# A linear-attention scan over pairs of tokens instead of single tokens

## The chip, the cores and the metric

One Trainium2 chip, all 8 NeuronCores, each with half a sequence of a batch of four. The metric is the device time in microseconds of the slowest core. The engines that matter: TensorE (matmuls), VectorE and GpSimd (elementwise work), ScalarE (copies and activations). VectorE and ScalarE reach both memories, SBUF and PSUM; GpSimd works in SBUF, TensorE writes to PSUM.

## What is computed

A block of feed-forward, attention, feed-forward on x of 4 x 256 x 256, each with a layer norm in front and a residual sum behind. The feed-forward is a mixture of 16 experts with a shared one. The attention is a recurrence over time per head (16 heads of 16 channels), and the change concerns only that:

```python
def step(S, inp):
    r_t, k_t, v_t = inp
    kv = k_t[..., :, None] * v_t[..., None, :]
    o = jnp.einsum('bhi,bhij->bhj', r_t, S + u[None, :, :, None] * kv)
    S = w[None, :, :, None] * S + kv
    return (S, o)
```

Here w is the decay of each key channel, exp(-exp(time_decay)), u is time_first. Then o is gated, projected by Wo and normalised.

## The kernel before, in words

Each core computes 128 tokens of one sequence. The cores with the second half also need the state that the first half leaves; they build it by one matmul of decayed keys and values (prefix_project, prefix_state, mask_state, other_sums). The 128 own tokens go through a true scan.

The stage is laid out with key channels on partitions: 256 channels are two groups (K = 2) of 128, ordered so that a partition holds channel i of head h. The state has a second index j (the value channel, D = 16), and these 16 are taken two at a time (UB = 2) in 8 batches (BATCHES). For batch b:

- TensorE, spread_v(b): two matmuls per unit with 0/1 matrices copy the value rows of channel j to all partitions, split in a high and a low part, into a PSUM bank of 512 columns (2 units x 2 groups x 128 tokens). Three banks take turns (VB).
- VectorE, outer(b) (L1022): the bank times the keys ks, in place in PSUM, 512 elements per partition. The keys lie one token late (ks has a zero in front), as do v_hi and v_lo, so that the scan gives the state before the token.
- VectorE, scan(b) (L1030): tensor_tensor_scan, state = decay * state + kv over 512 elements, decay_t from SBUF (zero at each row's first token, so that four rows can go in one instruction), kv from PSUM, the state to SBUF, in two buffers. The last two batches (SPLIT_AT = 6) are scanned unit by unit, 256 elements each.
- GpSimd (L471, L476): state times r_t, to SBUF, into one of three buffers (RS). The very last unit is done by VectorE, last_times_r (L1067).
- TensorE, sum_heads(g) (L1303): sums over the partitions of a head for two batches at a time, into the bank Y[0]. At its end gate_sums (L1039) on VectorE multiplies with the gate, and the projection by Wo and the second feed-forward follow.

Each engine has one hand-written order. VectorE: outer(b+1), scan(b), and between them, behind scans 1, 3 and 4, one piece of 256 elements each (prefix_keys, mask_state, own_values). GpSimd: the product of batch b, and behind batches 0, 1, 2 and 4 one other product of 256 elements (L481 for the g inputs, L485, L489, L493). TensorE: spread_v(b+2) ahead of what else belongs to batch b, with the g projection (L1253) in b = 1 ahead of spread_v(4). Waits: outer(b) for the bank, scan(b) for outer(b) and for GpSimd's product b-2 (whose state buffer it takes), GpSimd's product b for scan(b), spread_v(b) for scan(b-3), whose bank it takes.

The term of the token itself (u * r * k summed over a head, times v) is made apart: `own`, L485, own_sums, own_values, other_sums. ScalarE brings the projections from PSUM to SBUF: v_hi (L675), v_t (L677), ks (L679), r_t (L682).

In the first feed-forward, VectorE makes the low parts of the weights (w_lo, L782, both inputs in SBUF) while GpSimd scales by the routing weights (L427).

Of the kernel before, what the change touches and what calls it, by code (L numbers as in the profile page):

```python
# [21 lines left out]
F32 = mybir.dt.float32  # L22
F32R = mybir.dt.float32r
# [20 lines left out]
TILES = SHARED_TILES + ROUTED_TILES  # L44
CHUNK = (3, 4, 4, 4, 4, 4, 2)
# [40 lines left out]
UB = 2  # L86
BATCHES = D // UB
# [45 lines left out]
def macaron(nc, x_d, w_d, aw_d, c_d, decay_rows_d, times_d, out_d):  # L133
    ctx = ExitStack()
    with ctx:
# [51 lines left out]
        assert NR * WIDE <= 2 * UB * K * P + 2 * UB * K * P  # L187
# [3 lines left out]
        ks = in_raw((K, P + 1))  # L191
        v_hi, v_lo = sb("v_hi", [P, K, P + 1], F32R), sb("v_lo", [P, K, P + 1], F32R)
# [54 lines left out]
        decay_t = sb("decay_t", [P, UB * K, P])  # L247
# [21 lines left out]
        products.append(sil[:, 0, :].rearrange("p (u t) -> p u t", u=UB * K))  # L269
# [25 lines left out]
        def by_unit(part):  # L295
            return part.rearrange("p (u k) t -> p u k t", k=K)

# [38 lines left out]
        rs_last = sem("rs_last")  # L336
# [56 lines left out]
        def _(pool):  # L393
# [12 lines left out]
            for part in (v_hi, v_lo):  # L406
                nc.gpsimd.memset(part[:, :, 0:1].bitcast(F32), 0.0).then_inc(pads_set, 1)
# [39 lines left out]
            pool.wait_ge(decay_done, 1)  # L447
            for k in range(K):
                part = decay_t[:, k::K, :]
                nc.gpsimd.tensor_scalar(part, part, decay[:, k:k + 1], None, ALU.mult).then_inc(dt_done, 1)  # L450

            nc.gpsimd.memset(ks[:, :, 0:1], 0.0).then_inc(pads_set, 1)
# [12 lines left out]
            pool.wait_ge(r_out, 1)  # L465
            for b in range(BATCHES):
                pool.wait_ge(scan_done, b + 1)
                if b >= RS:
                    pool.wait_ge(sum_done, sums_of(b - RS))
                if b < SPLIT_AT:  # L470
                    nc.gpsimd.tensor_tensor(by_unit(rs(b)), by_unit(state[:, b % 2]), all_units(r_t[:]),  # L471
                                            ALU.mult).then_inc(rs_done, 1)
                else:
                    for u in range(units_of_pool(b)):
                        pool.wait_ge(scan_done, SPLIT_AT + (b - SPLIT_AT) * UB + u + 1)
                        nc.gpsimd.tensor_tensor(by_unit(rs(b))[:, u], by_unit(state[:, b % 2])[:, u], r_t[:],  # L476
                                                ALU.mult).then_inc(rs_done, 1)
# [22 lines left out]
        def _(act):  # L500
# [79 lines left out]
            def decays():  # L580
# [4 lines left out]
                nc.scalar.activation(lam_neg[:], lam[:], ACT.Copy, scale=-1.0).then_inc(lam_done, 1)  # L585
                nc.scalar.activation(decay[:], lam[:], ACT.Exp, scale=-1.0).then_inc(decay_done, 1)
# [143 lines left out]
        def _(dve):  # L730
# [293 lines left out]
            def scan(b, first, units):  # L1024

                dve.wait_ge(kv_done, b + 1)
                if b >= 2:
                    dve.wait_ge(rs_done, b - 1)
                part, cols = slice(first * K, (first + units) * K), slice(first * K * P, (first + units) * K * P)
# [3 lines left out]
                    values_of(b)[:, cols], 0.0, ALU.mult, ALU.add).then_inc(scan_done, 1)  # L1033
# [472 lines left out]
```

## Time and profile before

| | us |
|---|---|
| median of 3 runs | 129.08 (128.81 to 129.4) |
| the profiled execution | 129.41 |
| its span, slowest core (core 1) | 127.3 |
| spans of the 8 cores | 125.2 to 127.3 |
| first feed-forward, roughly | 0 to 66 |
| projections and scan stage | 69 to 91 |
| second feed-forward | 95 to 127 |

A row of the timeline gives start, duration, engine, line, operation and output<-inputs. A merged row ("x4") gives the time from the first start to the last end. Names of tiles that are cut from a larger buffer appear under its name: `raw` stands for state, ks, own and the products, `G` and `T` for the PSUM banks of the outer products. Durations of neighbours on one engine overlap by some 0.1 us; the distance of two starts is what an instruction costs in a row.

### The profile page before, as it was taken

Reading aid. Unit: us, or ns where it says so; the run is one execution under the profiler, and the core shown is the slowest. Engines: PE = TensorE matmul, PEld = TensorE weight load, DVE = VectorE, ACT = ScalarE, POOL = GpSimd, SP = SyncE. Lnnn points to the kernel's source line nnn. Section 1 sums busy time; section 2 is a strip of 40 time slices with the busy share of each in tenths; the row PEclk is TensorE's granted clock in tenths of the full one; section 3 lists DMA queues with packets and bytes.
Section 4 is the critical chain, followed back from the end, with each engine's and each line's share of the span. In section 5 each row is a group of like instructions: output and inputs, shape, how many; then the busy total and the mean of one; then the engine's idle time right before and its main releaser. Section 6 shows DMA issues by size and latency. Waiting matters only on the chain.

```text
span 127.3 us, 2365 instructions; the slowest of 8 cores (125.2 to 127.3 us)
## 1 busy us (share of the span) xinstructions
PE 117.0 (92%) x860; PEld 107.1 (84%) x860; DVE 85.7 (67%) x180; ACT 66.4 (52%) x124; POOL 44.8 (35%) x54
## 2 busy tenths in 40 slices
PE   5983999999999999998998996998899999999991
PEld 5873999999999999998987895765589888998991
DVE  0675799876967776667877899999467763440451
ACT  4455558196666466857395589916027324132330
POOL 4010000157055326433398437979200042133100
PEclk9999599999999999999999999999999999999999
DMA  3899981786567536796000000000000000000001
GB/s 95 197 277 279 310 296 19 208 256 176 148 157 232 214 88 171 180 276 277 8 0 0 0 0 0 8 0 3 0 0 0 5 0 0 0 0 0 5 0 41
DMA packets 4187, 12.50 MB, mean 98 GB/s; under 512 B 592, under 2 KB 1232, under 8 KB 4048
## 3 DMA queue, kind: packets, MB, share of 16 engines
q1 hardware_dynamic: 3888, 12.19, 32.6%
q10 hardware_dynamic: 288, 0.16, 0.4%
q8 instruction: 7, 0.11, 0.4%
q14 instruction: 4, 0.03, 0.1%
HBM read 12.22 MB, written 0.13 MB: 97 GB/s over the span
## 4 chain that ended last, share of the span: by engine, by line
PE 41%; issue 18%; POOL 14%; DVE 10%; ACT 7%; DMA 7%; SPq 1%; POOLq 0%; DVEq 0%
POOL sil L427 12%; DMA raw<-in_w 7%; PE G L1194 5%; PE U L1194 5%; PE Y L1129 4%; PE Y L1131 3%; PE Y L1130 3%; PE G L1198 2%; PE U L1198 2%; DVE raw L1030 2%; PE T L1210 2%; ACT L506 2%; PE U L1129 2%; PE U L1131 2%; PE U L1130 2%
## 5 line engine op out<-in xcount | busy, mean ns | idle before, releaser
L427 POOL TENSOR_TENSOR sil<-sil,cb 128x512 f32<-128x512 f32 (+1 forms) x11 | 16.9, 1542 | 39.4 <-ACT sil L561 21.7
L782 DVE TENSOR_TENSOR w_lo<-raw,w_hi 128x1024 fp32r<-128x1024 f32 (+2 forms) x21 | 22.9, 1104 | 2.7 <-ACT w_hi L553 2.7
L1129 PE MATMUL Y<-w_hi,turned_sb 128*128 128x256 f32 x75 | 21.7, 290 | 0.8 <-DVE w_lo L782 0.4
L1130 PE MATMUL Y<-w_hi,turned_sb 128*128 128x256 f32 x75 | 20.9, 279 | 0.0
L1131 PE MATMUL Y<-w_lo,turned_sb 128*128 128x256 f32 x75 | 20.9, 279 | 0.0
L553 ACT CAST w_hi<-raw 128x1024 fp32r<-128x1024 f32 (+2 forms) x20 | 19.0, 973 | 2.8 <-DMA raw<-in_w 2.8
L578 ACT CAST turned_sb<-T 128x512 fp32r<-128x512 f32 (+2 forms) x21 | 11.3, 540 | 11.5 <-PE T L1210 8.3
L803 DVE TENSOR_TENSOR T<-sil,U 128x512 f32<-128x512 f32 (+1 forms) x14 | 8.9, 638 | 10.2 <-POOL sil L427 10.0
L1129 PEld LDWEIGHTS Y<-w_hi,turned_sb 128*128 128x128 f32 x75 | 14.2, 189 | 1.4 <-issue 0.9
L1129 PE MATMUL U<-h_hi,w_hi 128*128 128x256 f32 x50 | 14.9, 298 | 0.0
L1130 PE MATMUL U<-h_hi,w_lo 128*128 128x256 f32 x50 | 14.6, 293 | 0.0
L1131 PE MATMUL U<-h_lo,w_hi 128*128 128x256 f32 x50 | 14.6, 292 | 0.0
L427 POOL TENSOR_TENSOR sil<-sil,comb 128x512 f32<-128x512 f32 (+1 forms) x5 | 5.4, 1077 | 25.9 <-ACT sil L564 25.9
L833 DVE TENSOR_TENSOR turned_sb<-T,turned_sb 128x512 fp32r<-128x512 f32 (+2 forms) x21 | 13.2, 629 | 1.9 <-ACT turned_sb L578 1.8
L561 ACT ACTIVATE sil<-G 128x512 f32<-128x512 f32 (+1 forms) x14 | 7.8, 555 | 12.5 <-PE G L1131 12.5
L1130 PEld LDWEIGHTS Y<-w_hi,turned_sb 128*128 128x128 f32 x75 | 14.1, 188 | 0.0
L1131 PEld LDWEIGHTS Y<-w_lo,turned_sb 128*128 128x128 f32 x75 | 14.1, 188 | 0.0
L806 DVE SCALAR_TENSOR_TENSOR raw<-U,rstd,sil 128x512 f32<-128x512 f32 (+2 forms) x7 | 4.9, 694 | 12.2 <-POOL sil L427 11.4
L1129 PE MATMUL G<-h_hi,w_hi 128*128 128x256 f32 x44 | 12.3, 280 | 0.0
L1131 PE MATMUL G<-h_lo,w_hi 128*128 128x256 f32 x44 | 12.2, 278 | 0.0
L1130 PE MATMUL G<-h_hi,w_lo 128*128 128x256 f32 x44 | 12.2, 278 | 0.0
L1129 PEld LDWEIGHTS U<-h_hi,w_hi 128*128 128x128 f32 x50 | 10.1, 202 | 0.1
(203 smaller groups left out, 271.7 us busy)
## 6 DMA issues: line engine op xcount, KB each, us to landing
raw<-in_w SPq DMA_DIRECT2D x15, 512.0 KB, 5.2
aw<-in_aw SPq DMA_DIRECT2D x1, 1280.0 KB, 10.7
raw<-in_w SPq DMA_DIRECT2D x3, 384.0 KB, 6.9
raw<-in_w SPq DMA_DIRECT2D x3, 256.0 KB, 3.4
cst<-in_consts SPq DMA_DIRECT2D x1, 514.5 KB, 7.6
x<-in_x ACTq DMA_DIRECT2D x1, 128.0 KB, 3.4
x<-in_x SPq DMA_DIRECT2D x1, 128.0 KB, 3.2
power_t<-in_decay_rows SPq DMA_DIRECT2D x1, 128.0 KB, 7.5
```

What stands on the lines that cost most here:

```text
L427: nc.gpsimd.tensor_tensor(by, by, weight, ALU.mult).then_inc(scaled_done, 1)
L553: nc.scalar.copy(piece(w_hi, i), raw[:, i % RAW, 0:n]).then_inc(hi_done, 1)
L561: nc.scalar.activation(sil[:, s % SR, 0:n], G[s % 2][:, 0:n], ACT.Silu).then_inc(sil_done, 1)
L578: nc.scalar.copy(it_hi[:, s % TR, 0:n], src).then_inc(it_hi_done, 1)
L782: nc.vector.tensor_tensor(piece(w_lo, i), raw[:, i % RAW, 0:n], piece(w_hi, i).bitcast(F32), ALU.subtract).then_inc(lo_done, 1)
L803: nc.vector.tensor_tensor(inter_of(s), sil[:, s % SR, 0:n], U[s % 2][:, 0:n], ALU.mult).then_inc(inter_done, 1)
L833: nc.vector.tensor_tensor(it_lo[:, s % TR, 0:n], src, it_hi[:, s % TR, 0:n].bitcast(F32), ALU.subtract).then_inc(it_lo_done, 1)
L1129: nc.tensor.matmul(out, m_h, w_h, start=first, stop=False)
L1130: nc.tensor.matmul(out, m_l, w_h, start=False, stop=False)
L1131: return nc.tensor.matmul(out, m_h, w_l, start=False, stop=last)
L1194: nc.tensor.matmul(out, h_hi[:, k, 0:P], columns(part, c, gu)[:, k, :], start=(k == 0 and part is w_hi), stop=False)
L1198: mm = nc.tensor.matmul(out, h_lo[:, k, 0:P], columns(w_hi, c, gu)[:, k, :], start=False, stop=(k == K - 1))
```

## The change

The scan goes over 64 pairs of tokens. For an even token t = 2i the state before it is S(i); over a pair it becomes w^2 S(i) + w kv(2i) + kv(2i+1). The state before the odd token is w S(i) + kv(2i). So:

- the keys are stored as kk[even] = w * k and kk[odd] = k, one plane each, shifted by a pair; the outer product multiplies the bank (tokens in order) with them, writes to SBUF, even and odd tokens to two planes (kv), and a new instruction, pair_up, adds the planes to pair_kv
- the scan takes pair_kv with the squared decay, 256 elements instead of 512 (128 when split)
- GpSimd's product reads each state element twice, for the even and the odd token; r_t holds w * r at odd tokens
- what an odd token gets from its even neighbour, (sum over the head of r(2i+1) k(2i)) v(2i), is a new term: r_odd, one product on GpSimd, one matmul in own_sums, one product on VectorE, one matmul in other_sums
- ScalarE's one copy of the keys becomes four instructions (kk odd, kk even twice, keys for the own term), that of r becomes four; v_t comes behind the keys
- spread_v(b) waits for outer(b-3) instead of scan(b-3); outer(b) waits for pair_up(b-1), since kv has one buffer
- the third product buffer moves from sil to the used weights of v; kv takes its place

```diff
-        state = in_raw((2, UB * K, P))
+        state, pair_kv = (in_raw((2, UB * K, PAIR_T)) for _ in range(2))
-        ks = in_raw((K, P + 1))
+        kk, keys = in_raw((2, K, PAIR_T)), in_raw((K, P))
+        r_odd = sb("r_odd", [P, K, PAIR_T])[:]
-        decay_t = sb("decay_t", [P, UB * K, P])
+        decay_t = sb("decay_t", [P, UB * K, PAIR_T])
+        kv = sil[:, 0, :].rearrange("p (a u i) -> p a u i", a=2, u=UB * K)
...
+        def both_tokens(part, u):
+            return by_unit(part)[:, u].unsqueeze(3).broadcast_to([P, K, PAIR_T, 2])
...
-                    nc.gpsimd.tensor_tensor(by_unit(rs(b)), by_unit(state[:, b % 2]), all_units(r_t[:]),
-                                            ALU.mult).then_inc(rs_done, 1)
+                    nc.gpsimd.tensor_tensor(rs(b).rearrange("p (u k) (i a) -> p u (k i) a", k=K, a=2),
+                                            state[:, b % 2].rearrange("p (u k) i -> p u (k i)", k=K).unsqueeze(
+                                                3).broadcast_to([P, UB, K * PAIR_T, 2]),
+                                            r_t[:].rearrange("p k (i a) -> p (k i) a", a=2).unsqueeze(1).broadcast_to(
+                                                [P, UB, K * PAIR_T, 2]), ALU.mult).then_inc(rs_done, 1)
...
+                    pool.wait_ge(k_all, 1)
+                    nc.gpsimd.tensor_tensor(own, own, keys, ALU.mult).then_inc(ruk_done, 1)
+                    nc.gpsimd.tensor_tensor(r_odd, r_odd, keys[:, :, 0::2], ALU.mult).then_inc(ruk_done, 1)
...
-            nc.scalar.copy(ks[:, :, 1:P + 1], by_k(half(U[1], 0))).then_inc(k_out, 1)
+            nc.scalar.copy(kk[:, odd, :, 1:], by_k(half(U[1], 0))[:, :, 1:P - 2:2]).then_inc(k_out, 1)
+            act.wait_ge(decay_done, 2)
+            for k in range(K):
+                nc.scalar.activation(kk[:, even, k, 1:], by_k(half(U[1], 0))[:, k, 0:P - 2:2], ACT.Copy,
+                                     scale=decay[:, k:k + 1]).then_inc(k_out, 1)
+            nc.scalar.copy(keys, by_k(half(U[1], 0))).then_inc(k_all, 1)
...
-            nc.scalar.copy(r_t[:], by_k(half(T[1], 0))).then_inc(r_out, 1)
+            nc.scalar.copy(r_t[:, :, 0::2], by_k(half(T[1], 0))[:, :, 0::2]).then_inc(r_out, 1)
+            for k in range(K):
+                nc.scalar.activation(r_t[:, k, 1::2], by_k(half(T[1], 0))[:, k, 1::2], ACT.Copy,
+                                     scale=decay[:, k:k + 1]).then_inc(r_out, 1)
+            nc.scalar.copy(r_odd, by_k(half(T[1], 0))[:, :, 1::2]).then_inc(r_out, 1)
...
-                bank = values_of(b).rearrange("p (u k t) -> p u k t", u=UB, k=K)
-                nc.vector.tensor_tensor(bank, all_units(ks[:, :, 0:P]), bank, ALU.mult).then_inc(kv_done, 1)
+                bank = values_of(b).rearrange("p (u i a) -> p u i a", u=UB, a=2)
+                two = kk.rearrange("p a k i -> p (k i) a")
+                if b:
+                    dve.wait_ge(pair_done, b)
+                nc.vector.tensor_tensor(kv.rearrange("p a (u k) i -> p u (k i) a", k=K),
+                                        two.unsqueeze(1).broadcast_to([P, UB, K * PAIR_T, 2]), bank,
+                                        ALU.mult).then_inc(kv_done, 1)
+            def pair_up(b):
+                dve.wait_ge(kv_done, b + 1)
+                if b >= 2:
+                    dve.wait_ge(scan_done, b - 1 if b - 2 < SPLIT_AT else SPLIT_AT + (b - 1 - SPLIT_AT) * UB)
+                nc.vector.tensor_tensor(pair_kv[:, b % 2], kv[:, 0], kv[:, 1], ALU.add).then_inc(pair_done, 1)
...
-                    values_of(b)[:, cols], 0.0, ALU.mult, ALU.add).then_inc(scan_done, 1)
+                    pair_kv[:, b % 2, part].rearrange("p u t -> p (u t)"), 0.0, ALU.mult, ALU.add).then_inc(scan_done, 1)
...
+                nc.vector.tensor_tensor(r_odd, Y[1][:, C:C + K * PAIR_T].rearrange("p (k i) -> p k i", k=K),
+                                        v_t[:, :, 0::2], ALU.mult).then_inc(own_done, 1)
...
             outer(0)
+            pair_up(0)
+            outer(1)
             scan(0, 0, UB)
-            outer(1)
+            pair_up(1)
             for b in range(1, SPLIT_AT):
                 outer(b + 1)
                 scan(b, 0, UB)
+                pair_up(b + 1)
                 for work in between.get(b, ()):
                     work()
             outer(BATCHES - 1)
+            pair_up(BATCHES - 1)
...
             def spread_v(b):
                 if b >= len(VB):
-                    pe.wait_ge(scan_done, b - len(VB) + 1)
+                    pe.wait_ge(kv_done, b - len(VB) + 1)
```

## Rows read from the trace of the kernel before

**Rows 1.** The page, part 1: busy time, share of the span, instructions.
```profile
PE 117.0 (92%) x860; PEld 107.1 (84%) x860; DVE 85.7 (67%) x180; ACT 66.4 (52%) x124; POOL 44.8 (35%) x54
```

**Rows 2.** Busy time by stretch: length, each engine's busy us, clock, DMA.
```profile
74.00:89.30 15.30, 13.58 (x102) 10.34 (x101) 15.10 (x22) 10.52 (x24) 12.51 (x14) 1.00 0.01 2
```

**Rows 3.** The timeline of VectorE in the scan stage.
```profile
73.96 0.69 DVE L1022 TENSOR_TENSOR G<-raw,G 128x512 f32<-128x512 f32 x1
74.69 1.22 DVE L1030 TENSOR_TENSOR_SCAN raw<-decay_t,G 128x512 f32<-128x512 f32 x1
75.82 0.67 DVE L1022 TENSOR_TENSOR G<-raw,G 128x512 f32<-128x512 f32 x1
...
80.51 0.69 DVE L1022 TENSOR_TENSOR G<-raw,G 128x512 f32<-128x512 f32 x1 [0.17 <-PE G L1288]
...
84.28 0.40 DVE L1060 TENSOR_TENSOR raw<-Y,cb 128x256 f32<-128x256 f32 x1
84.59 0.69 DVE L1022 TENSOR_TENSOR G<-raw,G 128x512 f32<-128x512 f32 x1
85.19 1.21 DVE L1030 TENSOR_TENSOR_SCAN raw<-decay_t,T 128x512 f32<-128x512 f32 x1
...
86.90 2.41 DVE L1030 TENSOR_TENSOR_SCAN raw<-decay_t,G 128x256 f32<-128x256 f32 x4
89.35 0.78 DVE L1067 TENSOR_TENSOR raw<-raw,r_t 128x256 f32<-128x256 f32 x1
```

**Rows 4.** The chain that ended last: start, us, what.
```profile
85.28 1.14 DVE raw L1030
86.48 1.28 POOL sil L471
...
90.83 0.44 DVE raw L1039
```

**Rows 5.** The timeline of VectorE at 70 us.
```profile
70.35 0.43 DVE L1006 TENSOR_TENSOR raw<-raw 128x256 f32<-128x256 f32 x1 [1.04 <-ACT raw L662]
```

**Rows 6.** The timeline of ScalarE.
```profile
67.72 0.29 ACT L514 ACTIVATE sd<-mv,eps 128x1 f32<-128x1 f32 x1 [0.71 <-DVE mv L751]
...
73.17 0.38 ACT L679 COPY raw<-U 128x256 f32<-128x256 f32 x1
...
74.66 0.37 ACT L682 COPY r_t<-T 128x256 f32<-128x256 f32 x1 [0.52 <-PE T L1253]
```

**Rows 7.** The timeline of GpSimd in the scan stage.
```profile
76.05 1.28 POOL L471 TENSOR_TENSOR raw<-raw,r_t 128x512 f32<-128x512 f32 x1 [1.10 <-DVE raw L1030]
...
87.75 2.09 POOL L476 TENSOR_TENSOR raw<-raw,r_t 128x256 f32<-128x256 f32 x3
```

**Rows 8.** The timeline of VectorE, then GpSimd, in the first feed-forward.
```profile
34.54 1.22 DVE L782 TENSOR_TENSOR w_lo<-raw,w_hi 128x1024 fp32r<-128x1024 f32 x1
42.90 1.22 DVE L782 TENSOR_TENSOR w_lo<-raw,w_hi 128x1024 fp32r<-128x1024 f32 x1
58.84 1.22 DVE L782 TENSOR_TENSOR w_lo<-raw,w_hi 128x1024 fp32r<-128x1024 f32 x1
...
34.93 1.98 POOL L427 TENSOR_TENSOR sil<-sil,cb 128x512 f32<-128x512 f32 x1 [3.83 <-ACT sil L561]
43.79 1.48 POOL L427 TENSOR_TENSOR sil<-sil,cb 128x512 f32<-128x512 f32 x1 [2.13 <-ACT sil L561]
59.58 1.07 POOL L427 TENSOR_TENSOR sil<-sil,cb 128x256 f32<-128x256 f32 x1 [1.98 <-ACT sil L561]
```

**Rows 9.** The same in the second feed-forward.
```profile
103.13 0.69 DVE L816 TENSOR_TENSOR raw<-raw,comb 128x512 f32<-128x512 f32 x1
...
103.25 1.52 POOL L427 TENSOR_TENSOR sil<-sil,comb 128x512 f32<-128x512 f32 x1 [13.41 <-ACT sil L564]
107.53 1.08 POOL L427 TENSOR_TENSOR sil<-sil,comb 128x512 f32<-128x512 f32 x1 [2.76 <-ACT sil L564]
```

**Rows 10.** The page, part 2: TensorE's granted clock in 40 slices, in tenths.
```profile
PEclk9999599999999999999999999999999999999999
```

More of the change, by code:

```diff
@@ L44 @@
 TILES = SHARED_TILES + ROUTED_TILES
+PAIR_T = P // 2
 CHUNK = (3, 4, 4, 4, 4, 4, 2)
@@ L86 @@
 UB = 2
+K_COPIES, R_COPIES = 1 + K, 2 + K
 BATCHES = D // UB
@@ L190, in macaron @@
         xm = {"v": in_raw((K, SEQ)), "k": in_raw((K, SEQ)), "r": in_raw((K, P)), "g": in_raw((K, P))}
-        ks = in_raw((K, P + 1))
-        v_hi, v_lo = sb("v_hi", [P, K, P + 1], F32R), sb("v_lo", [P, K, P + 1], F32R)
+        kk, keys = in_raw((2, K, PAIR_T)), in_raw((K, P))
+        even, odd = range(2)
+        r_odd = sb("r_odd", [P, K, PAIR_T])[:]
+        v_hi, v_lo = sb("v_hi", [P, K, P + 2], F32R), sb("v_lo", [P, K, P + 2], F32R)
         aw = sb("aw", [P, len(MIX) + 1, K, C])
@@ L267, in macaron @@
         VB = G + [T[0]]
-        products.append(sil[:, 0, :].rearrange("p (u t) -> p u t", u=UB * K))
+        products.append(aw[:, MIX.index("v")].rearrange("p k (h t) -> p (k h) t", t=P))
+        kv = sil[:, 0, :].rearrange("p (a u i) -> p a u i", a=2, u=UB * K)
         RS = len(products)
@@ L296, in by_unit, with two_tokens @@
             return part.rearrange("p (u k) t -> p u k t", k=K)
+        def two_tokens(part):
+            return part.rearrange("p k (i a) -> p k i a", a=2)
+        def both_tokens(part, u):
+            return by_unit(part)[:, u].unsqueeze(3).broadcast_to([P, K, PAIR_T, 2])
         def half(bank, i):
@@ L406, in _ @@
             for part in (v_hi, v_lo):
-                nc.gpsimd.memset(part[:, :, 0:1].bitcast(F32), 0.0).then_inc(pads_set, 1)
+                nc.gpsimd.memset(part[:, :, 0:2].bitcast(F32), 0.0).then_inc(pads_set, 1)
             for t in range(2):
@@ L445, in _ @@
             nc.gpsimd.tensor_tensor(v_this, w_v, v_last, ALU.subtract).then_inc(v_mixed_done, 1)
-            pool.wait_ge(decay_done, 1)
+            pool.wait_ge(decay_done, 2)
             for k in range(K):
                 part = decay_t[:, k::K, :]
-                nc.gpsimd.tensor_scalar(part, part, decay[:, k:k + 1], None, ALU.mult).then_inc(dt_done, 1)
-            nc.gpsimd.memset(ks[:, :, 0:1], 0.0).then_inc(pads_set, 1)
+                nc.gpsimd.tensor_scalar(part, part, decay_two[:, k:k + 1], None, ALU.mult).then_inc(dt_done, 1)
+            nc.gpsimd.memset(kk[:, :, :, 0:1], 0.0).then_inc(pads_set, 1)
             pool.wait_ge(ha_pre, 1)
@@ L1020, in outer, with scan @@
                 dve.wait_ge(vb_done, b + 1)
-                bank = values_of(b).rearrange("p (u k t) -> p u k t", u=UB, k=K)
-                nc.vector.tensor_tensor(bank, all_units(ks[:, :, 0:P]), bank, ALU.mult).then_inc(kv_done, 1)
-            def scan(b, first, units):
+                bank = values_of(b).rearrange("p (u i a) -> p u i a", u=UB, a=2)
[6 more added lines that the diff above has]
+            def pair_up(b):
                 dve.wait_ge(kv_done, b + 1)
                 if b >= 2:
+                    dve.wait_ge(scan_done, b - 1 if b - 2 < SPLIT_AT else SPLIT_AT + (b - 1 - SPLIT_AT) * UB)
+                nc.vector.tensor_tensor(pair_kv[:, b % 2], kv[:, 0], kv[:, 1], ALU.add).then_inc(pair_done, 1)
+            def scan(b, first, units):
+                dve.wait_ge(pair_done, b + 1)
+                if b >= 2:
                     dve.wait_ge(rs_done, b - 1)
-                part, cols = slice(first * K, (first + units) * K), slice(first * K * P, (first + units) * K * P)
+                part = slice(first * K, (first + units) * K)
                 nc.vector.tensor_tensor_scan(
@@ L1313, in other_sums @@
                     nc.tensor.matmul(by_k(out)[:, k, :], sm[:, k, :], rw[:, k, :], start=False, stop=False)
-                pe.wait_ge(own_done, 1)
+                pe.wait_ge(own_done, 2)
                 for k in range(K):
                     nc.tensor.matmul(by_k(out)[:, k, :], ident, own[:, k, :], start=False, stop=False)
+                nc.tensor.matmul(by_k(out)[:, :, 1::2], ident, r_odd, start=False, stop=False)
             def prefix_state():
@@ L1330, in own_sums @@
             def own_sums():
-                pe.wait_ge(ruk_done, 1)
+                pe.wait_ge(ruk_done, 2)
                 pe.wait_ge(g_out, 1)
-                nc.tensor.matmul(half(Y[1], 0), head_ones, own, start=True,
+                nc.tensor.matmul(half(Y[1], 0), head_ones, own, start=True, stop=True)
+                nc.tensor.matmul(Y[1][:, C:C + K * PAIR_T], head_ones, r_odd, start=True,
                                  stop=True).then_inc(diag_mm, 1)
             pe.wait_ge(dt_set, 2)
-            keep_clock(U[1], decay_t[:, 0, :], WARM_START)
+            keep_clock(U[1], decay_t[:, 0:2].rearrange("p u t -> p (u t)"), WARM_START)
             pe.wait_ge(ident_set, 1)
@@ L1480 @@
     decay_rows = np.ascontiguousarray(np.broadcast_to(a["attn_time_decay"].reshape(C)[order], (P, C)))
-    times = np.ascontiguousarray(np.broadcast_to(np.arange(P, dtype=np.float32), (P, K, P)))
+    even = (np.arange(P) // 2 * 2).astype(np.float32)
+    times = np.ascontiguousarray(np.broadcast_to(even, (P, K, P)))
     maps = []
```

38 lines of the change are left out of this document (21 added, 17 removed).

## The prediction

> **What bounds the kernel now.** I read the page's shares first, then the chain that ended last, then the scan stage engine by engine. TensorE is busy 92% of the span and VectorE 67%, so on the page VectorE looks free [rows 1]. That is an average over stages. Between 74.0 and 89.3 us VectorE is busy 15.10 of 15.30 us, and nothing feeds it late but for 0.17 us [rows 2, 3]. There it alternates an outer product and a scan; the chain goes over a scan into GpSimd's product, the head sums and the gate at 90.83 [rows 4]. So this stage ends when VectorE's list ends, with GpSimd second: 12.51 of 15.30 us.
>
> One step of the list now: outer products start 0.60 us apart when nothing is waited for, a 512-element scan adds 1.13, together 1.73 us; a 256-element piece between them adds 0.32 [rows 3]. The scan takes twice the time of the outer product for as many elements. That is what the change goes for.
>
> **The change, part by part.**
> *Scan halved.* 256 elements in place of 512: the four split scans of today are that size, 2.41 us for four, 0.60 each [rows 3]. Six scans save 0.53 each, 3.2 us; four split ones go to 128 elements and save about 0.27 each, 1.1 us. Together 4.3 us.
> *Sum of pairs, new.* Eight additions of 256 elements with both inputs and the output in SBUF. The nearest row is the difference of 0.43 us on VectorE [rows 5]; 0.33 of it shows when the next instruction follows unhindered. 8 x 0.33 = 2.6 us.
> *One buffer for the outer products.* outer(b) now waits for pair_up(b-1), which mostly stands right before it. An instruction that waits for the one before starts 0.04 after its end and not 0.09 before it (73.96 + 0.69 = 74.65 to 74.69, against 84.59 + 0.69 = 85.28 to 85.19) [rows 3]: 0.13 each, five times, 0.6 us.
> *Outer product.* Still 512 elements, PSUM in, but its SBUF input and its output now change region at every element (a even, a odd), 512 and 1024 bytes apart. No row shows such a pattern. Bounds: 0.60 us, the row of the same operation, and 1.13 us, the other 512-element instruction, at twice the time per element [rows 3]. Nothing suggests that it gets cheaper. Neither row is nearer (one in the operation, neither in the pattern), so I take the middle, 0.87.
> *Odd terms.* VectorE gets one 128-element product, 0.25 us; TensorE two small matmuls, hidden in its slack here (13.58 busy of 15.30 with fillers among it [rows 2]). ScalarE gets six more short copies, some 0.25 us each by their size against the 0.37 of 256 elements: the outer product waits for three of them. Today's one copy of the keys starts at 73.17 behind that of v; without v ahead the three end near 73.7, and VectorE comes to outer(0) at 73.96 [rows 3, 6]: hidden by 0.2. The r copies end near 75.8 and not 75.04; GpSimd's first product starts at 76.05 today and waits for its first scan in any case [rows 6, 7]. The g inputs come 0.8 us later, so the g projection and spread_v(4), which stands behind it on TensorE, do too: today VectorE waits 0.17 for it [rows 3]. Alone that would cost up to 0.9; in a longer stage it is hidden.
> *Before the stage.* One more decay exponential, some 0.2 us, sits ahead of 0.71 us of idle on ScalarE [rows 6].
>
> Added up on VectorE alone: -4.3 + 2.6 + 0.6 + 0.25 = -0.85 us with the outer product unchanged, +1.3 with 0.87.
>
> *What the sum leaves out: VectorE and GpSimd in each other's way.* Today's outer product and scan have one input in SBUF and one in PSUM. Beside them each of GpSimd's 512-element products takes 1.28 us [rows 7]. The feed-forward shows another picture. The w_lo instruction has both inputs in SBUF; GpSimd's product that starts under it takes 1.98 us and ends 1.15 after w_lo ends (34.54 + 1.22 = 35.76; 34.93 + 1.98 = 36.91); another takes 1.48 and again ends 1.15 after (44.12, 45.27); a 256-element one ends 0.59 after (60.06, 60.65) [rows 8]. It looks as if GpSimd stands still until VectorE is done. It goes the other way too: last_times_r, both inputs in SBUF, takes 0.78 us for 256 elements and ends at 90.13, 0.29 after GpSimd's last product (87.75 + 2.09 = 89.84) [rows 3, 7].
>
> The change moves the scan's input from PSUM to SBUF and adds the pair sum: both then have two SBUF inputs. GpSimd's products and 16 of VectorE's instructions exclude each other; only the outer product runs beside GpSimd. The Trainium skill says the same in "SBUF — State Buffer", section "Who interferes with whom": a VectorE instruction with two SBUF inputs contends with a GpSimd instruction that reads SBUF, and whoever starts first keeps the port for its whole length. By that rule this change can't gain, though it takes elements out of the scan; the trace agrees (0.29 and 1.15 us above). That a scan behaves as a w_lo does is not shown by any row; I take it.
>
> **The sum with exclusion.** Held parts. GpSimd: six products of 512; behind VectorE 1.15, but their new form reads each state element twice in a row, and the nearest row, the weights repeated 8 times, has 1.08 in place of 1.28 and ends 0.95 after VectorE (103.25 + 1.52 = 104.77; 103.82) [rows 9]. Middle 1.05: 6.3 us. Three of 256 and four side products at 0.59: 4.1. The new 128-element one, 0.3. Together 10.7. VectorE: six scans at 0.56 (0.66 less the 0.1 that overlaps), four at 0.29, eight sums at 0.31, last_times_r 0.29: 7.3. Sum 18.0 us. From 74.7, where the first sum can start, plus 0.7 for outer(1) during which nobody holds: 93.4 as the earliest end, against 90.13 now. Where an outer product outlasts GpSimd's product, or a product waits for its scan, nobody holds. I laid the pieces in each engine's order, the one that waits longer going first: a normal round is pair sum 0.35, GpSimd 1.05 with the outer product beside it, scan 0.56, about 2.0 us in place of 1.73; a side product adds about 0.6 to its round. last_times_r then ends at 95.35 (outer 0.87 apart), 93.7 (0.60, GpSimd 0.95), 95.8 (1.13). The tail behind it (sums, gate, second feed-forward) keeps its length. So +5.2: 129.41 + 5.2 = 134.6 for the profiled execution, which lay 0.33 above the median of 129.08. Forecast 134.3, its own range 132.5 to 135.5.
>
> **The rivals.**
> *The outer product at the high end.* In "Vector Engine (DVE) Microarchitecture Reference", section "Measured stream behaviour on trn2", the Trainium skill has streams that hop at every element at nearly twice the time per element; no row here shows it. With the upper bound of 1.13 from the rows the outer product outlasts GpSimd's product in each round, which becomes 2.2 us: 95.8 to 96.1, so 135.0. Chance 0.18.
> *The scan holds nothing, only the pair sum does.* For: every contended row is a plain elementwise instruction. Then the scan runs beside GpSimd: rounds of 1.65 to 2.2 and some 0.3 at each side product: 130 to 132, say 131. Chance 0.10. No exclusion at all but an outer product of 1.13: -0.85 + 8 x 0.53 = +3.4, 132.5. Chance 0.07.
> *Not slower.* No exclusion and an outer product that stays near 0.60: VectorE's list is then 0.85 us shorter, 128.2; if spread_v(4) is late by up to 0.9, 129.1. It decides as soon as the pair sum costs its 0.33 beside a running GpSimd product. Against it stand the contended pairs of [rows 8, 9] and last_times_r. Chance 0.09.
> *TensorE's clock.* The granted clock was at half, 1.2 of 2.4 GHz, for one slice of 3.2 us early in the run [rows 10]. The longer stage has the same TensorE work in 5 us more. If the clock falls at its end, 3.2 us at half rate cost 1.6: 136. Against: seven rounds bring matmuls every 2 us. Chance 0.06.
>
> **How the numbers follow.** Forecast 0.50, the others 0.18, 0.10, 0.07, 0.09 and 0.06. Leaving out the not-slower case and half of the 131 case on one side and part of the clock case on the other gives 131.2 to 136.3. About 0.5% is what a measurement of this kernel can tell from none: faster 0.04, same 0.06, slower 0.90.
>
> **What would show it.** Right: GpSimd's products at 1.5 us and more instead of 1.28, scans of 256 well above 0.66, pair sums above 0.43, VectorE with little idle and yet a last_times_r near 95; the start of outer(0) unchanged at 74.0. Wrong: GpSimd's products undisturbed at 1.1 to 1.3 while scans run beside them; an outer product still of 0.69; waits of VectorE for vb_done, which would put the loss on TensorE's order.

## The result, and the profile after

The changed kernel takes 134.7 us (median of 6 runs, 133.85 to 135.06) beside 129.24 for the one before, a ratio of 1.0425 [1.0379, 1.0471]: slower. The profiled execution took 134.34. The page of the profile after, span and part 1 (busy us and share by engine), answers [rows 1], and part 2 [rows 10]:

```profile
span 132.6 us, 2405 instructions; the slowest of 8 cores (130.7 to 132.6 us)
...
PE 120.9 (91%) x864; PEld 110.4 (83%) x864; DVE 90.1 (68%) x189; ACT 67.7 (51%) x131; POOL 44.7 (34%) x55
...
PEclk9998699999999999999999996899999999999999
```

VectorE is 4.4 us busier (90.1 against 85.7) although it scans half as many elements, and its share of the span is 68%, where it was 67%. The page can't say why: the stage can. The timeline of VectorE after (start, duration, line) answers [rows 3]; L1059 is the outer product, L1068 the pair sum, L1076 the scan, L1115 last_times_r, L1085 gate_sums:

```profile
73.97 1.09 DVE L1059 TENSOR_TENSOR sil<-raw_all,G 128x512 f32<-128x512 f32 x1
75.09 0.74 DVE L1068 TENSOR_TENSOR raw_all<-sil 128x256 f32<-128x256 f32 x1
75.94 1.07 DVE L1059 TENSOR_TENSOR sil<-raw_all,G 128x512 f32<-128x512 f32 x1
76.86 0.65 DVE L1076 TENSOR_TENSOR_SCAN raw_all<-decay_t,raw_all 128x256 f32<-128x256 f32 x1
77.44 0.39 DVE L1068 TENSOR_TENSOR raw_all<-sil 128x256 f32<-128x256 f32 x1
...
80.56 1.04 DVE L1059 TENSOR_TENSOR sil<-raw_all,G 128x512 f32<-128x512 f32 x1
81.44 1.12 DVE L1076 TENSOR_TENSOR_SCAN raw_all<-decay_t,raw_all 128x256 f32<-128x256 f32 x1
82.48 0.61 DVE L1068 TENSOR_TENSOR raw_all<-sil 128x256 f32<-128x256 f32 x1
...
84.13 1.25 DVE L1076 TENSOR_TENSOR_SCAN raw_all<-decay_t,raw_all 128x256 f32<-128x256 f32 x1
85.30 0.39 DVE L1068 TENSOR_TENSOR raw_all<-sil 128x256 f32<-128x256 f32 x1
...
91.93 2.29 DVE L1076 TENSOR_TENSOR_SCAN raw_all<-decay_t,raw_all 128x128 f32<-128x128 f32 x4
94.25 0.71 DVE L1115 TENSOR_TENSOR raw_all<-raw_all,r_t 128x256 f32<-128x256 f32 x1
95.68 0.42 DVE L1085 TENSOR_TENSOR raw_all<-Y,g_t 128x256 f32<-128x256 f32 x1 [0.71 <-PE Y L1355]
```

and the timeline of GpSimd after answers [rows 7]; L489 and L497 are the products, L512 a side product:

```profile
77.66 1.19 POOL L489 TENSOR_TENSOR raw_all<-raw_all,r_t 128x512 f32<-128x512 f32 x1 [2.10 <-DVE raw_all L1076]
...
82.78 1.35 POOL L489 TENSOR_TENSOR aw<-raw_all,r_t 128x512 f32<-128x512 f32 x1
84.09 0.74 POOL L512 TENSOR_TENSOR raw_all<-r_t,power_c 128x256 f32<-128x256 f32 x1
85.46 1.27 POOL L489 TENSOR_TENSOR raw_all<-raw_all,r_t 128x512 f32<-128x512 f32 x1 [0.63 <-DVE raw_all L1076]
...
92.52 2.17 POOL L497 TENSOR_TENSOR raw_all<-raw_all,r_t 128x256 f32<-128x256 f32 x3 [1.09 <-DVE raw_all L1076]
```

Two things are to be read. First, a round in which nobody is in the way: outer(1) starts at 75.94 and outer(2) at 77.94, so outer product, scan and pair sum take 2.00 us, where 1.73 was enough before. The outer product of 1.04 to 1.09 has eaten what the scan saves. Second, the same scan that takes 0.65 at 76.86, while GpSimd waits, takes 1.25 at 84.13. GpSimd's L512 had started at 84.09; it ends undisturbed at 84.83, and the scan at 85.38, 0.55 later. The other way round, the pair sum that starts at 85.30 ends at 85.69; GpSimd's product starts under it at 85.46 and ends at 86.73, 1.04 after the sum. last_times_r ends at 94.96, where it ended at 90.13.

Grouped by line and form, VectorE between 72 and 96 us after (busy us, mean ns | idle before):

```profile
L1059 DVE TENSOR_TENSOR sil<-raw_all,G 128x512 f32<-128x512 f32 x6 | 6.4, 1066 | 0.3
L1076 DVE TENSOR_TENSOR_SCAN raw_all<-decay_t,raw_all 128x256 f32<-128x256 f32 x6 | 5.3, 876 | 0.0
L1068 DVE TENSOR_TENSOR raw_all<-sil 128x256 f32<-128x256 f32 x8 | 4.2, 531 | 0.1
L1076 DVE TENSOR_TENSOR_SCAN raw_all<-decay_t,raw_all 128x128 f32<-128x128 f32 x4 | 2.3, 632 | 0.0
```

The scans cost 0.876 us in the mean where 0.65 is their own length, the sums 0.531 where it is 0.39, and the four scans of 128 elements, half of the work, cost 2.29 us where 256 elements each took 2.41 [rows 3].

Where the time is, in medians over the eight cores of each profiled run: outer(0) starts at 73.2 (before: 72.8); from there to the end of last_times_r 21.0 us (16.2); from the start of gate_sums to the end of the span 36.9 (36.5). So 4.8 us of the loss lie in the stage, 0.4 ahead of it and 0.4 behind. The 4.8 are the same on every core within 0.2; the 0.4 ahead is less sure, since the cores of one run start outer(0) up to 2.2 us apart (71.8 to 73.96 before).

### The profile page after: what moved, and what is told of

It is laid out like the page before. It is cut to its first block, busy times and chain, and to the rows that moved or that the text cites. A ratio compares the mean times of both kernels' runs of the same rounds, so it can differ in the third digit from the quotient of the medians.

```text
span 132.6 us, 2405 instructions; the slowest of 8 cores (130.7 to 132.6 us)
## 1 busy us (share of the span) xinstructions
PE 120.9 (91%) x864; PEld 110.4 (83%) x864; DVE 90.1 (68%) x189; ACT 67.7 (51%) x131; POOL 44.7 (34%) x55
## 4 chain that ended last, share of the span: by engine, by line
PE 36%; issue 19%; POOL 17%; DVE 15%; DMA 6%; ACT 5%; SPq 1%; POOLq 0%; DVEq 0%
POOL sil L442 10%; DMA raw_all<-in_w 6%; PE G L1246 5%; PE U L1246 4%; PE Y L1181 4%; DVE sil L1059 3%; PE Y L1183 3%; PE Y L1182 3%; DVE raw_all L1076 2%; PE G L1250 2%; PE U L1250 2%; PE T L1262 2%; POOL raw_all L489 2%; PE U L1181 2%; PE U L1182 2%
## 5 line engine op out<-in xcount | busy, mean ns | idle before, releaser
L442 POOL TENSOR_TENSOR sil<-sil,cb 128x512 f32<-128x512 f32 (+1 forms) x11 | 15.9, 1446 | 41.6 <-ACT sil L584 23.3
L815 DVE TENSOR_TENSOR w_lo<-raw_all,w_hi 128x1024 fp32r<-128x1024 f32 (+2 forms) x21 | 22.9, 1103 | 3.0 <-ACT w_hi L576 2.9
L576 ACT CAST w_hi<-raw_all 128x1024 fp32r<-128x1024 f32 (+2 forms) x20 | 19.0, 973 | 2.5 <-DMA raw_all<-in_w 2.5
L839 DVE SCALAR_TENSOR_TENSOR raw_all<-U,rstd,sil 128x512 f32<-128x512 f32 (+2 forms) x7 | 4.9, 694 | 12.4 <-POOL sil L442 11.6
L1183 PEld LDWEIGHTS U<-h_lo,w_hi 128*128 128x128 f32 x50 | 10.2, 205 | 0.0
```

Of the source, the lines that this page charges most:

```text
L442: nc.gpsimd.tensor_tensor(by, by, weight, ALU.mult).then_inc(scaled_done, 1)
L576: nc.scalar.copy(piece(w_hi, i), raw[:, i % RAW, 0:n]).then_inc(hi_done, 1)
L815: nc.vector.tensor_tensor(piece(w_lo, i), raw[:, i % RAW, 0:n], piece(w_hi, i).bitcast(F32), ALU.subtract).then_inc(lo_done, 1)
L1183: return nc.tensor.matmul(out, m_h, w_l, start=False, stop=last)
```

## The experiments

My theory had two parts: an outer product whose hops at every element cost it some 0.3 to 0.5 us, and an exclusion between GpSimd and every VectorE instruction with two SBUF inputs, the scan included. Against it stood: a scan that holds nothing, the one kv buffer, TensorE that is late or slowly clocked, and (once the profile was there) the question which of the hops costs. Costs below are differences of ratios times 129.2 us, uncertain by 0.5 to 0.8 us each. Beside them stands, where it matters, the length of the stage in the profiled run, from outer(0) to the start of gate_sums, median of the eight cores: 16.9 us before, 21.7 after. It repeats within some 0.1 us from core to core, but for single cores that are up to 0.3 off.

**The writing of the outer product.** e1 keeps kk and kv with even and odd tokens next to each other; the outer product runs straight through, and the pair sum reads at stride two.

```diff
-        kk, keys = in_raw((2, K, PAIR_T)), in_raw((K, P))
+        kk_flat, keys = in_raw((K, P)), in_raw((K, P))
...
-                nc.vector.tensor_tensor(kv.rearrange("p a (u k) i -> p u (k i) a", k=K),
-                                        two.unsqueeze(1).broadcast_to([P, UB, K * PAIR_T, 2]), bank,
-                                        ALU.mult).then_inc(kv_done, 1)
+                nc.vector.tensor_tensor(kv.rearrange("p (u k) t -> p u k t", k=K), all_units(kk_flat), bank,
+                                        ALU.mult).then_inc(kv_done, 1)
...
-                nc.vector.tensor_tensor(pair_kv[:, b % 2], kv[:, 0], kv[:, 1], ALU.add).then_inc(pair_done, 1)
+                nc.vector.tensor_tensor(pair_kv[:, b % 2], kv[:, :, 0::2], kv[:, :, 1::2], ALU.add).then_inc(pair_done, 1)
```

> The changed kernel with the keys and the outer products stored token after token: the outer product reads and writes contiguously, and the pair sum takes every second element of one region instead of two planes. Theory A (the outer product's hops cost 0.3 us each, and VectorE and GpSimd exclude each other where VectorE has two SBUF inputs): the outer products go from 1.06 to 0.69 us each, 0.29 apart less; part of it turns into waiting for GpSimd, so of 8 x 0.29 = 2.3 us some 1 to 1.5 come out: 133.2 to 133.7. Theory B (VectorE's own list is all that counts): 2.3 less, 132.4. If strides cost the pair sum as they cost the outer product, each grows by up to 0.2 and both come out 1 us higher.

Ratio 1.033 [1.0287, 1.0374]: 1.2 us back of 5.5; the stage is 1.6 shorter. VectorE's groups in e1, outer product, scan, pair sum:

```profile
L1059 DVE TENSOR_TENSOR sil<-raw_all,G 128x512 f32<-128x512 f32 x6 | 4.1, 682 | 0.3
L1075 DVE TENSOR_TENSOR_SCAN raw_all<-decay_t,raw_all 128x256 f32<-128x256 f32 x6 | 6.2, 1030 | 0.0
L1067 DVE TENSOR_TENSOR raw_all<-sil 128x256 f32<-128x256 f32 x8 | 4.3, 531 | 0.1
```

Eight outer products are 0.38 us shorter each, 3.1 us, but the scans behind them come earlier, into GpSimd's products, and grow from 0.876 to 1.030 us. Reading at stride two costs the sum nothing: one that nobody holds takes 0.39 us here, as it does with two straight planes (77.44 in the timeline after). From the timeline of VectorE in e1:

```profile
77.95 0.39 DVE L1067 TENSOR_TENSOR raw_all<-sil 128x256 f32<-128x256 f32 x1
```

e6 splits the hop: keys read in order, products still written to two planes.

```diff
-                                        two.unsqueeze(1).broadcast_to([P, UB, K * PAIR_T, 2]), bank,
+                                        kk_flat.rearrange("p k (i a) -> p (k i) a", a=2).unsqueeze(1).broadcast_to([P, UB, K * PAIR_T, 2]), bank,
```

> The changed kernel with the keys interleaved (contiguous read), while the outer product still writes to two planes. If reading and writing in hops cost alike and don't add up, it stays at 1.0 us or a little under (1.06 both, 0.69 neither); if the cost is in reading, 0.7. In time: 134.0 to 134.7 in the first case, 133.2 in the second.

Ratio 1.0426 [1.036, 1.0493], and in the same group of its trace:

```profile
L1059 DVE TENSOR_TENSOR sil<-raw_all,G 128x512 f32<-128x512 f32 x6 | 6.5, 1076 | 0.3
```

The hopping write alone carries the whole cost; a hopping read beside it adds nothing (1.066 with both). A hopping read without the write was not run.

**Does a scan exclude GpSimd?** e3 is the kernel before, single tokens and all, but the outer product goes to two SBUF buffers and the scan reads it there.

```diff
-                nc.vector.tensor_tensor(bank, all_units(ks[:, :, 0:P]), bank, ALU.mult).then_inc(kv_done, 1)
+                nc.vector.tensor_tensor(kv[b % 2].rearrange("p (u k t) -> p u k t", u=UB, k=K), all_units(ks[:, :, 0:P]), bank,
+                                        ALU.mult).then_inc(kv_done, 1)
...
-                    values_of(b)[:, cols], 0.0, ALU.mult, ALU.add).then_inc(scan_done, 1)
+                    kv[b % 2][:, cols], 0.0, ALU.mult, ALU.add).then_inc(scan_done, 1)
```

> The kernel before with one thing changed: the outer product writes to SBUF (two buffers in used weights and in sil) and not in place in PSUM, so the scan of 512 elements has both inputs in SBUF. Same count and size of VectorE's instructions. Theory A (exclusion): scan and GpSimd's product can't overlap; a round is GpSimd 1.15 and scan 1.13 = 2.3 us instead of 1.73 to 2.03, scans last well over 1.22 us: 133 to 134. Theory B (no exclusion for a scan): 129.2 within 0.5, scans of 1.22 us beside GpSimd's products of 1.28.

Ratio 1.0413 [1.0372, 1.0454]. Moving one input of the scan from PSUM to SBUF, with no pair anywhere, costs 5.3 us; the stage is 5.1 longer. The two buffers bring waits with them (left out of the lines above), but VectorE idles for only one of them, 0.5 us on the slowest core, and the outer products, 0.66 to 0.69, cost no more into SBUF than in place: the rest is in the scans. The timelines of e3, VectorE, then GpSimd:

```profile
78.91 2.00 DVE L1038 TENSOR_TENSOR_SCAN raw<-decay_t,sil 128x512 f32<-128x512 f32 x1
```

```profile
78.56 1.26 POOL L474 TENSOR_TENSOR raw<-raw,r_t 128x512 f32<-128x512 f32 x1
79.79 1.55 POOL L488 TENSOR_TENSOR raw<-raw 128x256 f32<-128x256 f32 x1
```

The scan, 1.22 us before [rows 3], starts under GpSimd's product and ends 1.09 after the product's end at 79.82, which is nearly its own full length; L488 starts under the scan, takes 1.55 us for 256 elements and ends 0.43 after it (80.91, 81.34). Each stands still for the other. The rival of a scan that holds nothing is out.

e4 takes the changed kernel and moves the other input: decay_t is copied into a free half of a PSUM bank, and the scan reads it from there.

```diff
+            nc.scalar.copy(decay_p, decay_t[:]).then_inc(dp_done, 1)
...
-                    decay_t[:, part].rearrange("p u t -> p (u t)"),
+                    decay_p[:, part].rearrange("p u t -> p (u t)"),
```

> The changed kernel, but ScalarE copies the decay tile to a free half bank of PSUM (0.37 us more on ScalarE ahead of the key copies) and the scan reads it there: the scan has one SBUF input, the pair sum still two. Theory A (exclusion): scans of 256 go from a mean of 0.88 back to 0.66 us, those of 128 from 0.63 to about 0.43, 2.1 us together; the pair sums then meet GpSimd's products more often: 133.0 to 134.0. Theory B: unchanged, 134.7 within 0.4.

Ratio 1.0313 [1.0274, 1.0352], 1.4 us back; the stage is 2.0 shorter (the median span falls from 131.75 to 129.8). VectorE's groups in e4:

```profile
L1083 DVE TENSOR_TENSOR_SCAN raw_all<-U,raw_all 128x256 f32<-128x256 f32 x6 | 4.0, 665 | 0.0
L1072 DVE TENSOR_TENSOR raw_all<-sil 128x256 f32<-128x256 f32 x8 | 3.8, 472 | 0.1
```

The scan has its own length again, with the same values in; the sums, still on two SBUF inputs, have not (0.472 against 0.39).

**The exclusion as a whole.** In e2 and e2b GpSimd only writes zeros in place of the products state times r_t, so the scan's output is left out of the result; e2 is the changed kernel, e2b the one before.

```diff
-                        nc.gpsimd.tensor_tensor(two_tokens(by_unit(rs(b))[:, u]), both_tokens(state[:, b % 2], u),
-                                                two_tokens(r_t[:]), ALU.mult).then_inc(rs_done, 1)
+                        nc.gpsimd.memset(by_unit(rs(b))[:, u], 0.0).then_inc(rs_done, 1)
```

> The changed kernel with GpSimd's products of state and r replaced by memsets of the same tiles (the scan's output is left out of the result); GpSimd then writes and reads nothing in these places. Theory A (exclusion with reads of GpSimd): scans 0.66 and 0.43, pair sums 0.39, contended only by the side products; about 2.4 us of contention go, and the tail gets some 0.5 shorter: 131.5 to 132.3. Theory B: only the tail behind the last product gets shorter, 134.2 to 134.7.

> The kernel before with GpSimd's products of state and r replaced by memsets (the scan's output is left out of the result), as in e2_after_pool_writes: the baseline for it. Today VectorE's instructions there have one SBUF input, so only last_times_r (0.78 us, held up by 0.36) and the tail change: 0.3 to 0.6 us less, 128.2 to 128.5. The difference of e2_after_pool_writes (1.024) to it is then what VectorE's longer list costs, the rest of 1.0425 what exclusion costs.

e2b: 0.9968 [0.9937, 1.0], e2: 1.024 [1.0207, 1.0273]. The gap between the two layouts shrinks from 4.25% to 2.7%, from 5.5 to 3.5 us: 2.0 us belong to GpSimd's products (2.4 of the stage's 4.8), and more than half of the loss stays without them. Groups in e2:

```profile
L1071 DVE TENSOR_TENSOR_SCAN raw_all<-decay_t,raw_all 128x256 f32<-128x256 f32 x6 | 4.4, 739 | 0.0
L1063 DVE TENSOR_TENSOR raw_all<-sil 128x256 f32<-128x256 f32 x8 | 3.5, 441 | 0.1
```

The zeros hold nobody up, so e2 is a fair reference: its four split scans take 1.36 us with memsets under them, the same as in e4, where the scan has one SBUF input. The timelines of VectorE and GpSimd in e2:

```profile
90.08 1.36 DVE L1071 TENSOR_TENSOR_SCAN raw_all<-decay_t,raw_all 128x128 f32<-128x128 f32 x4
90.64 0.94 POOL L493 MEMSET raw_all<- 128x256 f32 x3 [1.83 <-DVE raw_all L1071]
```

Part of what stays is exclusion too. The side products still read SBUF: 6 x (0.739 - 0.65) + 8 x (0.441 - 0.39) = 0.9 us. In the stage e2 is 2.4 us above e2b, so 1.5 us are the list itself, and the rest of the 3.5 lies ahead of the stage and behind it, as above.

**The single buffer.** e7 gives kv a second buffer, so that outer(b) no longer waits for pair_up(b-1).

```diff
-                    dve.wait_ge(pair_done, b)
-                nc.vector.tensor_tensor(kv.rearrange("p a (u k) i -> p u (k i) a", k=K),
+                    dve.wait_ge(pair_done, b - 1)
+                nc.vector.tensor_tensor(kvs[b % 2].rearrange("p a (u k) i -> p u (k i) a", k=K),
```

> The changed kernel with two buffers for the outer products (the second in used weights of r), so outer(b) doesn't wait for pair_up(b-1). Theory A (exclusion sets the rounds, the wait is a small term): at most 0.13 x 5 = 0.6 us less, 134.0 to 134.7. If the single buffer were the cause of the loss, 2 us or more less.

Ratio 1.0422 [1.0359, 1.0485] against 1.0425. Its stage is 0.7 us shorter, on all cores alike, as the sum of the waits (0.6) would have it; the interval of the ratio, 0.8 us to either side, is too wide to show that. The one buffer is a real but small part of the loss.

**TensorE.** In the trace after its clock fell inside the stage. Busy time by stretch (PE, PEld, DVE, ACT, POOL, clock), after:

```profile
76.00:80.00 4.00, 1.83 (x13) 1.51 (x11) 3.90 (x6) 3.94 (x12) 2.34 (x3) 1.00 0.00 0
80.00:84.00 4.00, 3.93 (x22) 2.89 (x23) 3.90 (x6) 3.29 (x8) 4.00 (x5) 0.57 0.02 6
```

After 4 us in which TensorE was busy 1.83 its mean granted clock was 0.57 of 2.4 GHz: some 3.4 of these 4 us at the lower level, 1.2 GHz. e10 puts spread_v(4) ahead of the g projection and 14 filler transposes behind it.

```diff
-                if b + 2 < BATCHES:
+                if b + 2 < BATCHES and b != 2:
                     spread_v(b + 2)
...
                 if b == 1:
+                    spread_v(4)
+                    keep_clock(Y[0], ident, 14)
                     pe.wait_ge(xm_g_done, 1)
```

> The changed kernel with spread_v(4) ahead of the g projection and fourteen filler matmuls in TensorE's 2.2 us of idle time before it. Its trace has TensorE at half clock from 80 to 83.5 us. Theory A (VectorE and GpSimd exclude each other and set the stage): at most 0.4 us less, 134.2 to 134.8. Theory C (TensorE's late start and half clock carry the loss): 1.5 us less or more, 133.2 or under.

Windows of e10:

```profile
76.00:80.00 4.00, 4.00 (x30) 3.78 (x29) 3.76 (x6) 3.94 (x13) 1.48 (x2) 1.00 0.01 4
80.00:84.00 4.00, 4.00 (x39) 3.86 (x42) 4.00 (x6) 2.99 (x9) 3.37 (x5) 1.00 0.01 2
```

TensorE is busy throughout and clocked in full, and the ratio is 1.0467 [1.0407, 1.0527]. Its stage is 0.1 us longer than that of the changed kernel. In neither trace does VectorE wait for a matmul between outer(0) and last_times_r, so the slow matmuls cost nothing. The fillers end later than the idle that they replace, so e10 doesn't say what a better order of TensorE would give.

**Taking all of it away.** Three versions of the pair scan avoid the hop and most or all of the exclusion. All three read the decay from PSUM, as e4 does; in e5 and e8 spread_v(b) waits for the pair sum b-3, since the sum still reads the bank. e8b joins e1, e4 and e7; only its sums still have both inputs in SBUF.

> Three single mends together: token order for keys and products, decay tile in PSUM, two buffers. Only the eight pair sums still have two SBUF inputs. Theory A: outer products 0.69, scans 0.66 and 0.43, pair sums of 0.39 when free and up to 0.9 under a GpSimd product: 130.5 to 131.5. The mends alone took 1.6 and 1.8 us in ratio to the kernel before, so added up 134.7 - 3.4 - 0.5 = 130.8.

e5 leaves the outer product in place in PSUM, like the kernel before, and adds the pair by a reduction with a single PSUM input:

```diff
+                bank = values_of(b).rearrange("p (u i a) -> p (u i) a", u=UB * K, a=2)
+                nc.vector.tensor_reduce(pair_kv[:, b % 2].rearrange("p u i -> p (u i)"), bank, AX_X, ALU.add).then_inc(pair_done, 1)
```

> The changed kernel without any VectorE instruction of two SBUF inputs in the scan rounds: outer product in place in PSUM and contiguous, the pair sum as a tensor_reduce over neighbours in PSUM (reads 512 elements, some 0.69 us instead of 0.39), the decay tile in PSUM. Theory A (exclusion): everything runs uncontended, VectorE's list is 8 x 0.6 + 8 x 0.6 + 6 x 0.6 + 4 x 0.33 and the between pieces, about 0.8 longer than the pair version of the sum of the prediction would be alone: gate at 91.5 to 92.5, 130.0 to 131.0; GpSimd's products all 1.2 to 1.3 us. Theory B (list length): outer 2.3 shorter, sum 2.4 longer than in the changed kernel: 134.5.

e8 cuts the outer product in two of 256 elements, even tokens to SBUF, odd ones in place in PSUM, so that the sum has one input in each:

```diff
+                nc.vector.tensor_tensor(dve_even, kk[:, even].unsqueeze(1).broadcast_to([P, UB, K, PAIR_T]), bank[:, 0],
+                                        ALU.mult).then_inc(kv_done, 1)
+                nc.vector.tensor_tensor(bank[:, 1], kk[:, odd].unsqueeze(1).broadcast_to([P, UB, K, PAIR_T]), bank[:, 1],
+                                        ALU.mult).then_inc(kv_done, 1)
...
+                nc.vector.tensor_tensor(pair_kv[:, b % 2], kv[:, b % 2], bank[:, :, :, 1], ALU.add).then_inc(pair_done, 1)
```

> A pair version meant to beat both: two outer products of 256 elements, even tokens to SBUF, odd tokens in place in PSUM (PSUM read at every second element), the pair sum of one SBUF and one PSUM input, the decay tile in PSUM, two buffers. No VectorE instruction of the rounds has two SBUF inputs. Theory A: no contention; list per round 3 x 0.33 + 0.60 = 1.6 against 1.73: 128.5 to 129.5 if PSUM strides are free, 130 to 131 if each strided instruction costs 0.1 to 0.2 more. Theory B (contention is not the cause): 132 or more.

| | ratio [95%] | back, us | stage shorter, us |
|---|---|---|---|
| e8b | 1.0137 [1.0077, 1.0197] | 3.7 | 3.6 |
| e5 | 1.0154 [1.0105, 1.0203] | 3.5 | 3.5 |
| e8 | 1.0128 [1.0063, 1.0194] | 3.8 | 4.3 |

By the times, e1 and e4 gave 2.6 us one by one and e7 nothing, and 3.7 together in e8b; but the intervals are too wide for such a sum. By the stage they gave 1.6, 2.0 and 0.7, which is 4.3, and 3.6 together. So the three overlap a little; nothing shows that they gain from each other. e5's groups, VectorE, then GpSimd:

```profile
L1068 DVE TENSOR_REDUCE raw_all<-G 128x256 f32<-128x512 f32 x6 | 4.0, 675 | 0.1
```

```profile
L491 POOL TENSOR_TENSOR raw_all<-raw_all,r_t 128x512 f32<-128x512 f32 x4 | 4.7, 1171 | 1.1 <-DVE raw_all L1079 1.1
```

With no two SBUF inputs on VectorE during the rounds, GpSimd's product has its own length of 1.17; but a reduction takes 0.67 us for what an addition does in 0.39. e8's groups:

```profile
L1062 DVE TENSOR_TENSOR sil<-raw_all,G 128x256 f32<-128x256 f32 x6 | 2.5, 416 | 0.6 <-PE G L1348 0.6
L1064 DVE TENSOR_TENSOR G<-raw_all,G 128x256 f32<-128x256 f32 x6 | 2.5, 423 | 0.0
L1073 DVE TENSOR_TENSOR raw_all<-sil,G 128x256 f32<-128x256 f32 x6 | 2.4, 403 | 0.1
```

Nothing is held, and stride two in PSUM, reading or writing, costs nothing. From outer(0) to the end of last_times_r e8 takes as long as single tokens (16.15 us beside 16.18). But then the gate waits for the head sums of GpSimd's last product, 1.26 us and not 0.71. VectorE's timeline in e8:

```profile
90.90 0.42 DVE L1093 TENSOR_TENSOR raw_all<-Y,g_t 128x256 f32<-128x256 f32 x1 [1.26 <-PE Y L1363]
```

That is 0.5 us; outer(0) starts 0.5 later and the tail is 0.4 longer. A wait is left, 0.6 us for spread_v(4): the one that the prediction saw hidden in a longer stage is bare again in a shorter one. e9 is e8 with e10's order on TensorE (10 fillers) and the last two units' products on VectorE:

```diff
-            return UB - (b == BATCHES - 1)
+            return 0 if b == BATCHES - 1 else UB
...
-            last_times_r(UB - 1)
+            for u in range(UB):
+                last_times_r(u)
```

> e8_split_outer with three mends of what its trace still shows: spread_v(4) goes ahead of the g projection on TensorE (VectorE waited 0.65 us for it), ten filler matmuls stand in TensorE's idle time before the g inputs, and VectorE makes both products of the last batch (GpSimd's last one ended at 90.17, VectorE's at 89.64). 0.65 and 0.2 us less, and no half clock: 129.0 to 129.8 against 130.8; that is level with the kernel before, not under it by more than 0.5%.

Ratio 1.0087 [1.0052, 1.0122]: the lowest of the pair versions, though its interval overlaps that of e8, and still above single tokens. The timeline of its VectorE shows where the wait went:

```profile
82.75 0.42 DVE L1108 TENSOR_TENSOR raw_all<-T,cst 128x256 f32<-128x256 f32 x1 [0.47 <-PE T L1388]
```

mask_state now waits for TensorE in place of outer(4). And the arithmetic of a round leaves little to win: two half outer products at 0.33, a scan at 0.60 and a sum at 0.31 are 1.57 against 1.73 [rows 3], 0.16 in each of six rounds, about 1.0 us. The odd product takes 0.2 of it, the wait 0.47 and a wait of the first scan for the decay's bank 0.2, and one more product stands on VectorE at the end: the stage is 17.2 us, before 16.9. A start 0.6 later and a tail 0.4 longer come on top.

## Why the prediction was right, and where it missed

The forecast was 134.3 us and the time 134.7, in the range and in its narrower one. By its steps:

- *Outer product 0.87 apart between 0.60 and 1.13.* 0.88 to 0.92 measured (80.56 to 81.44, 75.94 to 76.86), nearer the middle than the bound of 1.13. The time alone could not have told this: 134.7 lies as near to that rival's 135.0 as to 134.3. The middle was an average of two bounds and no mechanism, so that it fits so well is partly luck, and its reason was right only in part: of "changes region at every element", input and output, the write alone costs (e1, e6).
- *Scan and pair sum.* 0.58 apart unhindered against 0.60; 0.31 to 0.34 against 0.33. The list by itself was to give +1.3; e2 against e2b leaves 1.5.
- *Single buffer.* Forecast 0.6; the stage of e7 is 0.7 shorter.
- *Exclusion, the scan in it.* Taken with no row to show it, and right: e3 and e4. Its mark in the profile was wrongly put. The prediction looked for "GpSimd's products at 1.5 us and more"; they have 1.19 to 1.35, and it is VectorE that was held, at 0.876 per scan and up to 0.89 per sum. The sum over both engines doesn't care who waits, so the end came out nearly right: last_times_r at 94.96 against 95.35, +4.8 where the working said +5.2. It was over by 0.6 in the part of the exclusion: with the measured list of 1.5, about 3.3 us, forecast 3.9. A held 512-element product cost 1.04, as taken (1.05). The "16 of VectorE's instructions" are 18 in the prediction's own sum: ten scans and eight pair sums.
- *Hidden work.* ScalarE's key copies did not delay outer(0) (73.97 on the slowest core, as before), and the late spread_v(4) was covered; in e8, with the cover gone, it was 0.65 us, under the bound of 0.9.
- *"The tail behind it keeps its length", and the start of outer(0) unchanged.* Both missed in the medians of the eight cores: 36.9 us for 36.5 from the gate's start on, and 73.2 for 72.8 ahead. This +0.8 and the stage's -0.4 partly cancelled; with the stage exact, the forecast would have been 133.9, 0.8 short.
- *The clock rival.* Some 3.4 us at half rate did come, but in mid-stage and not at its end, and e10 shows no price. What the price of 1.6 assumed, that TensorE is then the one waited for, was not so.

The Trainium skill's rule in "SBUF — State Buffer", section "Who interferes with whom", that whoever starts first keeps the port, holds here: in e3 both partners of a contended pair end 1.09 and 0.43 us after the other's end. The rule speaks of VectorE instructions with two SBUF inputs, and the runs show that a scan is one.

## What to carry to other kernels

Halving the elements of one instruction is worth little when it moves an input from PSUM to SBUF beside a busy GpSimd: count, for each instruction of the new form, how many inputs lie in SBUF, and lay both engines' held times end to end before trusting a sum of VectorE's list. Keep writes straight and let the reader take the stride. And judge mends of one stage by the length of the stage on every core as well as by the kernel's time: here the times, uncertain by 0.5 to 0.8 us, made three mends look worth more together than one by one, and the stage says the reverse.

## What the runs showed that was not expected

- A 512-element product from PSUM that writes alternately to two planes 1024 bytes apart takes 1.07 us in place of 0.68; the same alternation on a read costs nothing on top of it (e1, e6). At stride two, 256 elements cost nothing more: read in SBUF (the sum of e1, 0.39), read or written in PSUM (0.40 to 0.42 in e8).
- The tail's 0.4 us lie mostly in the down matmuls of the feed-forward. TensorE's timeline, one group of nine of them and the next instruction, after:

```profile
108.56 0.28 PE L1181 MATMUL Y<-w_hi,turned_sb 128*128 128x256 f32 x1
...
109.64 0.60 PE L1262 MATMUL T<-ident,raw_all 128*128 128x128 f32 x4
```

and the same before:

```profile
103.69 0.28 PE L1129 MATMUL Y<-w_hi,turned_sb 128*128 128x256 f32 x1
...
104.72 0.60 PE L1210 MATMUL T<-ident,raw 128*128 128x128 f32 x4
```

Nine in 1.08 us after and in 1.03 before, at full clock and with the same instructions: 0.120 us apart instead of 0.1145, which over the 75 of them is some 0.4 us. The first feed-forward has 150 of the same matmuls, and they too are 0.1197 us apart in the mean after and 0.1163 before, some 0.5 us: enough for the 0.4 by which outer(0) starts later. The losses ahead of the stage and behind it may well have one source. Every kernel of the pair layout has a tail of 36.9 to 36.95, and e2b and e3, which keep the layout before, have 36.5. All pair versions share the new places of their tiles in SBUF, but also other things; which of them it is was not tried and stays open.
